# A four-block gated transformer on one core: where the third block's gate input is normalised, turned and multiplied

### What is the reference?

```python
x = x + tanh(g_xattn[2]) * L2_xattn(ctx, ctx, layernorm(x), mask)      # 16 heads of 16: "narrow" attention
x = x + tanh(g_ffn[2])   * L2_ffn(layernorm(x))

def L2_ffn(x):
    logits = x @ gate_w                                # 8 experts
    top_val, top_id = max(logits), argmax(logits)
    xs = x * sigmoid(top_val)
    routed = (silu(xs @ rt_gate[e]) * (xs @ rt_up[e])) @ rt_down[e]      # e = top_id of each row
    return swiglu(x, sh_gate, sh_up, sh_down) + routed
```

### Which lines change?

The 16 tiles are fed as 8 pairs in the order 4, 6, 0, 2, 8, 10, 12, 14 (first tile of each pair). A pair's rows are normalised into `inner`, turned into one whole PSUM bank (6, 2, 3, 4, 5, 3, 4, 5), copied by one ScalarE instruction, and multiplied; the logits go to bank 0 in place of 7. Statistics are aggregated, and roots taken, by groups of four tiles: three groups inside the attention, the last behind it. Six pairs are normalised inside `dve_attention`. On TensorE two pairs are turned and multiplied ahead of the turn of the last tile's probabilities, one is turned ahead of the last outputs, and the others follow those; the outputs of pair 6 stand ahead of the turn of tile 15, no longer behind it. The constant tables (`pe_tables`, `dve_tables`), the order of experts and the triangle `earlier` are made inside the attention too.

```diff
 def pe_attention(...):
         for t in range(NT):
+            if feed and t == NT - 1:
+                of_pair(t)
             pe_turn_probabilities(pe, n, t)
...
+                if t < NT - 1:
+                    of_pair(t)
+                if t == NT - 2:
+                    pe_feed_turn(pe, 0)
+                    pe.wait_ge(p_kept, 3 * (g0 + t + 1))
+                    pe_feed_turn(pe, 1)
+                    for i in range(2):
+                        pe_feed_product(pe, i)
...
+        if feed:
+            pe_tables(pe)
         weigh(PAIRS - 1)
+        if feed:
+            pe_feed_turn(pe, 2)
+            pe.wait_ge(xt_fed, 2)
         outputs(PAIRS - 1)
+        if feed:
+            for i in range(3, FEED_PAIRS):
+                pe_feed_turn(pe, i)
+                pe_feed_product(pe, i - 1)
+            pe_feed_product(pe, FEED_PAIRS - 1)
 def act_attention(...):
+            if feed and t == NT - 2:
+                for i in range(2):
+                    act_feed_copy(act, i)
+        keep_outputs(PAIRS - 1)
+        if feed:
+            for i in range(2, FEED_PAIRS):
+                act_feed_copy(act, i)
 def dve_attention(...):
+                    if feed and t >= NT - 2:
+                        if t == NT - 2:
+                            for g in range(2):
+                                dve_root(dve, None, g * TG, (g + 1) * TG)
+                        dve_feed_rows(dve, t - NT + 2)
...
+        if feed:
+            dve_feed_rows(dve, 2)
+        for u in range(PAIRS - 3 if biased else PAIRS - 2, PAIRS):
+            for t in range(2 * u, 2 * u + 2):
+                if t >= NT - 4:
+                    residual(t)
+                statistics(t)
+            if feed and u == PAIRS - 3:
+                dve_feed_rows(dve, 3)
+            elif feed and u == PAIRS - 2:
+                dve_root(dve, None, 2 * TG, 3 * TG)
+                dve_feed_rows(dve, 4)
+                dve_feed_rows(dve, 5)
+                dve_tables(dve)
+    FEED = (4, 6, 0, 2, 8, 10, 12, 14)
+    FEED_PAIRS = len(FEED)
+    FEED_BANKS = (6, 2, 3, 4, 5, 3, 4, 5)
+    def pe_feed_turn(pe, i):
+        pe.wait_ge(rows_fed, i + 1)
+        if i >= 5:
+            pe.wait_ge(xt_fed, i - 2)
+        for n in range(2):
+            ins = turn(pe, inner[:, FEED[i] + n, :], psum[:, FEED_BANKS[i], n * D:(n + 1) * D])
+        ins.then_inc(xt_turned, 1)
+    def act_feed_copy(act, i):
+        act.wait_ge(xt_turned, i + 1)
+        act.copy(xnT[:, :, FEED[i] * P:(FEED[i] + 2) * P].rearrange("p k (n c) -> p k n c", n=2),
+                 psum[:, FEED_BANKS[i], :].rearrange("p (n k c) -> p k n c", n=2, k=KD)).then_inc(xt_fed, 1)
+    def dve_feed_rows(dve, i):
+        for t in range(FEED[i], FEED[i] + 2):
+            ins = normalise(dve, inner[:, t, :], x, t)
+        ins.then_inc(rows_fed, 1)
 def pool_shared_head(pool):
+        def after(t):
+            if t in (8, 12, 15):
+                g = (8, 12, 15).index(t)
+                pool_root(pool, 1e-5, g * TG, (g + 1) * TG)
+            if t == 12:
+                pool_order(pool)
+                pool.affine_select(out=earlier, ...)
+        pool_attention(pool, 5, shared_bo, after)
 def dve_best_expert(dve):
-        dve_aggregate(dve)
-        dve_root(dve)
-        dve_feed_input(dve, x, lambda: dve_tables(dve))
+        dve_root(dve, None, 3 * TG, NT)
+        for i in range(FEED_PAIRS - 2, FEED_PAIRS):
+            dve_feed_rows(dve, i)
```

More of the change, by code:

```diff
@@ L651, in weighed_bank, with pe_attention @@
         return psum[:, 7 if u < PAIRS - 1 else 1, :]
-    def pe_attention(pe, n, wo, w_query=None, at_end=None):
+    def pe_attention(pe, n, wo, w_query=None, feed=False):
         g0, pair0 = NT * n, PAIRS * (n - 5)
@@ L725, in pe_attention @@
         for t in range(NT):
+            if feed and t == NT - 1:
+                of_pair(t)
             pe_turn_probabilities(pe, n, t)
-            if w_query is None:
+            if feed:
                 if t + 2 < NT:
@@ L731, in pe_attention @@
                     turn_tile(t + 3)
-                of_pair(t)
+                if t < NT - 1:
[6 more added lines that the diff above has]
+                        pe_feed_product(pe, i)
             else:
@@ L740, in pe_attention, with act_attention @@
                     project(t + 3)
+        if feed:
+            pe_tables(pe)
         weigh(PAIRS - 1)
-        if at_end:
-            at_end()
+        if feed:
+            pe_feed_turn(pe, 2)
+            pe.wait_ge(xt_fed, 2)
         outputs(PAIRS - 1)
[L746 to L750, removed]
+        if feed:
[3 more added lines that the diff above has]
+            pe_feed_product(pe, FEED_PAIRS - 1)
+    def act_attention(act, n, scale, q_bias=None, feed=False):
         g0 = NT * n
@@ L765, in keep_outputs @@
         def keep_outputs(u):
-            act_keep_outputs(act, n, u)
+            act.wait_ge(weighed, g0 + 2 * u + 2)
+            act.copy(outT[:, :, :].rearrange("p g c -> p (g c)"), weighed_bank(u)).then_inc(outputs_kept, 1)
         def keep_probabilities(t):
@@ L802, in act_attention, with dve_attention @@
                 keep_query(t + 3)
-        if not outputs_later:
-            keep_outputs(PAIRS - 1)
-    def dve_attention(dve, n, biased, gate, before, after=None):
+            if feed and t == NT - 2:
[5 more added lines that the diff above has]
+                act_feed_copy(act, i)
+    def dve_attention(dve, n, biased, gate, before, after, feed=False):
         g0, pair0 = NT * n, PAIRS * (n - 5)
@@ L819, in statistics @@
             vs()
-            if after:
-                after(t)
+            after(t)
         for t in range(NT):
@@ L1510, in sp_decoder, with pe_feed_product @@
                 sp.dma_start(WqT, wq4[layer + 1]).then_inc(wq_landed, 16)
+    FEED = (4, 6, 0, 2, 8, 10, 12, 14)
+    FEED_PAIRS = len(FEED)
+    FEED_BANKS = (6, 2, 3, 4, 5, 3, 4, 5)
     def gate_out():
[L1515 to L1519, removed]
+        return psum[:, 0, 0:NT * E].rearrange("p (t e) -> p t e", e=E)
+    def pe_feed_turn(pe, i):
[5 more added lines that the diff above has]
+        ins.then_inc(xt_turned, 1)
+    def pe_feed_product(pe, i):
+        if i == 0:
+            pe.wait_ge(router_landed, 16)
+        pe.wait_ge(xt_fed, i + 1)
+        for t in range(FEED[i], FEED[i] + 2):
             for k in range(KD):
@@ L1522, in product @@
                                 start=(k == 0), stop=(k == KD - 1))
[L1523 to L1549, removed]
+        if i == FEED_PAIRS - 1:
+            ins.then_inc(logits_made, 1)
+    def act_feed_copy(act, i):
[3 more added lines that the diff above has]
+    def dve_feed_rows(dve, i):
+        for t in range(FEED[i], FEED[i] + 2):
+            ins = normalise(dve, inner[:, t, :], x, t)
+        ins.then_inc(rows_fed, 1)
     rows_fed, xt_turned, xt_fed = sem("rows_fed"), sem("xt_turned"), sem("xt_fed")
@@ L1805, in pe_shared_head @@
         pe.wait_ge(acc_added, NG * (LAYERS + E))
-        pe_attention(pe, 5, woT)
+        pe_attention(pe, 5, woT, feed=True)
     def act_shared_head(act):
-        act_attention(act, 5, 1.0 / 16.0)
+        act_attention(act, 5, 1.0 / 16.0, feed=True)
     def dve_shared_head(dve):
@@ L1814, in before, with after @@
                 dve_root(dve, None, 3 * TG, NT)
-        dve_attention(dve, 5, True, tanh_g[:, 2:3], before)
+        def after(t):
+            if t % TG == TG - 1:
+                dve_aggregate(dve, t - TG + 1, t + 1)
+        dve_attention(dve, 5, True, tanh_g[:, 2:3], before, after, feed=True)
     def pool_shared_head(pool):
-        pool_attention(pool, 5, shared_bo)
+        def after(t):
+            if t in (8, 12, 15):
[3 more added lines that the diff above has]
+                pool_order(pool)
+                pool.affine_select(out=earlier, in_=ones[:, :], compare_op=ALU.is_ge, fill=0.0, base=-1,
+                                   pattern=[[1, P]], channel_multiplier=-1).then_inc(const_made, 1)
+        pool_attention(pool, 5, shared_bo, after)
     SROW = prep[:, 4096:]
@@ L1891, in pe_tables @@
         pe.wait_ge(const_made, 5)
-        pe.wait_ge(rows_fed, 1)
+        pe.wait_ge(xt_fed, 1)
         pe.matmul(psum[:, 6, 0:P], ones[:, :], earlier, start=True, stop=True)
@@ L2016, in pool_routed @@
         total, base = TOTALS[r], sum(TOTALS[:r])
-        if r == 0:
-            pool.affine_select(out=earlier, in_=ones[:, :], compare_op=ALU.is_ge, fill=0.0, base=-1,
-                               pattern=[[1, P]], channel_multiplier=-1).then_inc(const_made, 1)
         def fetch_weights(c):
@@ L2320, in pe_best_expert @@
     def pe_best_expert(pe):
-        pe_tables(pe)
-        pe.wait_ge(router_landed, 16)
-        pe_feed_input(pe)
         pe_counts(pe, 0, wide[:, 0])
@@ L2328, in act_best_expert @@
     def act_best_expert(act):
-        act_feed_input(act)
         act.wait_ge(gating_product, 2)
@@ L2337, in dve_best_expert @@
         best = wide[:, 0]
-        dve_aggregate(dve)
```

(11 more changed lines are left out.)

### What does the profiler show before the change?

The page is one execution under the profiler, slowest core; times in us unless marked ns, Lnnn a source line. Parts: engine busy times, 40 slices in busy tenths (PEclk is TensorE's granted clock), DMA queues, the critical chain, the costliest instruction groups (busy, mean ns, idle before and its releaser), DMA issues.

```text
span 3365.8 us, 39094 instructions
## 1 busy us (share of the span) xinstructions
PE 3081.7 (92%) x14866; PEld 2105.6 (63%) x14866; DVE 1853.1 (55%) x3026; ACT 1186.8 (35%) x2206; POOL 630.0 (19%) x958
## 2 busy tenths in 40 slices
PE   7989899999999999999999999779978699995996
PEld 5667767677767766776666666455646444453664
DVE  5986788558756865783211003853237565664113
ACT  4433323542353245322221222421224245552332
POOL 1306301000100010002000000320434331111453
PEclk9999999999999999999999999879989899996998
DMA  5100100010001001000100000003640011012633
GB/s 136 60 1 1 53 1 1 13 65 1 1 28 51 1 1 52 26 1 1 38 26 13 13 0 19 1 5 106 246 135 1 26 38 37 30 39 80 222 121 107
DMA packets 85392, 150.98 MB, mean 45 GB/s; under 512 B 26357, under 2 KB 62743, under 8 KB 80471
## 3 DMA queue, kind: packets, MB, share of 16 engines
q1 hardware_dynamic: 70327, 77.15, 7.4%
q0 software_dynamic: 14880, 71.33, 6.1%
HBM read 173.14 MB, written 17.56 MB: 57 GB/s over the span
## 4 chain that ended last, share of the span: by engine, by line
PE 76%; DVE 11%; ACT 4%; issue 3%; DMA 3%; POOL 3%; SPq 0%; ACTq 0%; POOLq 0%; DVEq 0%
PE psum L391 10%; PE psum L414 9%; PE psum L1640 7%; PE psum L1628 7%; PE psum L1302 6%; PE psum L1314 6%; PE psum L2119 5%; PE psum L2140 3%; DVE row L2949 2%; PE psum L427 2%; PE psum L1000 2%; PE psum L381 2%; PE psum L2273 2%; POOL shared L871 2%; DMA L_results<-shared,prep 2%
## 5 line engine op out<-in xcount | busy, mean ns | idle before, releaser
L391 PE MATMUL psum<-Vt,shared 128*128 128x256 f32 (+1 forms) x1600 | 365.1, 383 | 12.9 <-ACT shared L552 12.0
L414 PE MATMUL psum<-Kt,xnTt 128*128 128x512 f32 (+1 forms) x960 | 343.9, 508 | 0.5 <-ACT xnTt L497 0.5
L391 PEld LDWEIGHTS psum<-Vt,shared 128*128 128x128 f32 (+1 forms) x1600 | 298.3, 190 | 68.4 <-issue 31.0
L414 PEld LDWEIGHTS psum<-Kt,xnTt 128*128 128x128 f32 x960 | 179.4, 189 | 158.6 <-issue 153.4
L2949 DVE TENSOR_REDUCE row<-psum 128x1 f32<-128x128 f32 (+7 forms) x256 | 187.7, 754 | 120.0 <-PE psum L2698 117.9
L1314 PEld LDWEIGHTS psum<-expert_w,prep 128*128 128x128 f32 x1024 | 194.6, 190 | 78.1 <-issue 57.9
L1314 PE MATMUL psum<-expert_w,prep 128*128 128x256 f32 x1024 | 240.8, 379 | 0.0
L1302 PE MATMUL psum<-weights,expert_w 128*128 128x512 f32 x512 | 240.3, 593 | 0.0
L2838 ACT ACTIVATE prep<-psum 128x512 f32<-128x512 f32 (+3 forms) x384 | 171.1, 490 | 141.9 <-PE psum L2720 141.4
L1202 DVE SCALAR_TENSOR_TENSOR bias<-Kt,small,bias 128x1232 f32<-128x1232 f32 x96 | 149.2, 1554 | 129.7 <-ACT Kt L1186 128.5
L588 DVE TENSOR_REDUCE row<-shared 128x16 f32<-128x1232 f32 x112 | 160.7, 1434 | 101.9 <-ACT shared L506 70.4
(11 more groups left out here) (403 smaller groups left out, 5906.2 us busy)
## 6 DMA issues: line engine op xcount, KB each, us to landing
expert_w<-in_L_xattn_Wf SPq DMA_DIRECT2D x16, 512.0 KB, 5.6
weights<-q_parts SPq DMA_DIRECT2D x32, 144.0 KB
weights<-k_parts SPq DMA_DIRECT2D x96, 48.0 KB
weights<-in_L_xattn_Wk SPq DMA_DIRECT2D x4, 1024.0 KB, 5.0
weights<-in_L_xattn_Wv SPq DMA_DIRECT2D x4, 1024.0 KB, 7.1
weights<-in_L_xattn_Wq SPq DMA_DIRECT2D x4, 1024.0 KB, 5.5
weights<-in_L_xattn_Wo SPq DMA_DIRECT2D x4, 1024.0 KB, 5.4
weights<-in_L_ffn_w SPq DMA_DIRECT2D x8, 512.0 KB, 4.6
```

The lines of the kernel that those rows point to most:

```text
L391: ins = pe.matmul(o_bank(t), probT[0:rows, t % 2, c, :], Vt[0:rows, t // TB, c, :], start=(c == 0), stop=(c == CH - 1))
L414: ins = pe.matmul(flat[:, par * 3 * BANK + at:par * 3 * BANK + at + cols], xnTt[:, par, k, :], Kt[:, t // TB, k, src:src + cols], start=(k ...
```

### How fast was the old version?

| | |
|---|---|
| median of three runs | 3372.87 us (3367.98 to 3376.18) |
| profiled execution, its own time | 3367.07 us |
| its span | 3365.8 us |
| mean granted TensorE clock | 0.963 |
| TensorE busy (matmul) | 3081.7 us (92%) |
| VectorE busy | 1853.1 us (55%) |
| ScalarE busy | 1186.8 us (35%) |
| GpSimd busy | 630.0 us (19%) |

### What was expected?

A serial chain at the seam between the third block's attention and experts, not TensorE's work, was taken as the bound: 28.6 us becoming 8.6. With -20 + 2.5 - 1.5 = -19 us, 3354 us was predicted, range 3346 to 3363.

### Did it help?

The kernel needs nearly the same time, 0.4% less.

| | before | with the change |
|---|---|---|
| median | 3372.53 us (8 runs, 3367.98 to 3378.88) | 3360.4 us (8 runs, 3355.7 to 3364.52) |
| ratio, 95% interval | | 0.996 (0.9949 to 0.9972) |
| profiled execution: own time, span | 3367.07, 3365.8 us | 3361.59, 3360.1 us |
| mean granted TensorE clock | 0.963 | 0.959 |

The kernel became 12.1 us faster; the interval says 9.4 to 17.2 us. 3354 us was forecast, a gain of 19.

The account below looks back on a forecast made before the run.

Parts of the forecast that it names:

- Statistics and aggregation take 2.2 us, the root 2.4: Behind the last outputs: four tiles' statistics and aggregation about 2.2 us, the four-column root with its small steps about 2.4 us.
- The last two pairs take 4 us: After the last root: normalising two pairs, and turning, copying and multiplying the last of them, estimated at 4 us.
- A full clock gives 1.5 us back in the experts: At the experts' start: TensorE idles less beforehand, so a full clock instead of 0.58 in the first 4 us saves 1.5 us.
- The last outputs come about 2 us later, and VectorE's rows delay tiles 14 and 15 by 0.5 us: In the attention's end: TensorE's earlier feeding delays last outputs about 2 us; VectorE's rows between shift and sum cost about 0.5 us.
- Pairs 2 to 5 fit into the time in which the roots are awaited: Behind the last outputs: feeding pairs 2 to 5 fits into the wait for the roots, within 8.6 us in place of 28.6.
- The sum: Whole kernel: -20 us at the seam, +2.5 us of delays, -1.5 us from the experts' clock, giving -19 us.
- The strongest way to the other side: Clock at 0.50 before last outputs and over the experts' first 22 us of products; about 3376 us, slower by over 0.2% 0.03.

### Why was the prediction right in direction and too large?

**The main cause.** The kernel before aggregated all statistics and took one root for sixteen tiles behind the attention, then fed the tiles to the gate one by one: 28.6 us from the last outputs' first addition to the logits, with TensorE idle for 8.2 us and then at a granted clock of 0.50 (1.2 GHz). With the change 11.4 us remain, because twelve of the sixteen tiles have their root early and, but for one product, are turned and multiplied in waits and ahead of the last outputs. The whole seam, counted from GpSimd's multiplication of the last tile's probabilities to the shared expert's first second product (a product of its second layer of weights), went from 53.7 to 39.2 us. That this is the cause, and not the pairing, was shown by undoing it: with pairs kept, but all of them behind the last outputs, the kernel took 3360.93 us, as fast as the change (3360.4); with the same pairs behind one root of sixteen tiles it took 3371.64 us, no faster than before (ratio 0.9999, interval 0.9986 to 1.0011). 10.7 us lie between these two. From that multiplication to the logits the second takes 11.8 us longer in the traces: 8.5 us are TensorE's empty wait for the one root, and 3.3 us come from more pairs at the granted clock of 0.50.

**"Statistics and aggregation take 2.2 us, the root 2.4".** Right within 0.2 us: 2.2 us (2238.30 to 2240.51) and 2.6 us to the first normalised row.

**"The last two pairs take 4 us" (from the first row normalised behind the last root to the logits).** Missed, and the step that failed, together with the clock below: 6.64 us. A product of pair 5 (1.00 us) stood between the last two turns. The clock fell to 0.50 at about 2245 us, so the last two products took 3.23 us, where the products of the first two pairs took 1.92 at 1.00. Without the product of pair 5 and at 1.00 the rows give 3.9 us, an estimate: 0.79 to the first turn, 0.66 and 0.49 for two turns, 1.92 for the products. So the 4 us had left out the order in TensorE's stream and the clock. Moving pair 5's product forward took only 0.4 us off in one execution, where the clock fell sooner still.

**"A full clock gives 1.5 us back in the experts".** Missed in sign: the first expert products took 0.7 us more, not less, because the clock was at 0.50 for their first 4.1 us (until 2258.6 us), and before only for their first 2.8. The forecast took TensorE's idle wait for the root as what lowers the clock. But with eight products of 128x512 put into that wait in the kernel before, which left 1.3 us of it, the clock fell as the fourth tile was turned all the same, and that kernel took 3367.53 us (ratio to the kernel before 0.9983). With one product of the changed kernel moved forward, it fell right behind 4 us in which TensorE was busy for all 4.00. In the kernel before, turning and multiplying by eight columns kept TensorE's rows full, 15.76 of 16 us, at 0.50; with sixteen products ahead of them the same instructions ran at 1.00 for 10 us. What lowers the clock at this seam stays open, and no run here separates turns from eight-column products. The Trainium skill, "TensorE: Matmul & The Clock Gate", Part 4, says that the full clock doesn't engage for turns in TensorE's transpose mode. Here the measurement decides otherwise: four turns took 0.63 us at a granted clock of 1.00 and 1.09 at 0.50.

**"The last outputs come about 2 us later, and VectorE's rows delay tiles 14 and 15 by 0.5 us".** The first was right: +2.0 us. The second was not: from tile 13's multiplication by the reciprocal to tile 14's it is 7.36 us before and 7.35 after, from tile 14's to tile 15's 7.41 and 7.42, as the rows are normalised while VectorE would wait for the exponential.

**"Pairs 2 to 5 fit into the time in which the roots are awaited".** Missed by one product: from 2238.04 to 2242.0 us pairs 3 to 5 were turned and pairs 2 to 4 multiplied. There was room for the product of pair 5, as TensorE then stood idle for 1.9 us, but in its stream that product stands behind the turn of pair 6, which waits for the last root.

**The sum.** Forecast 20 - 2.5 + 1.5 = 19 us. In the two traces the seam gives 17.15 - 2.0 - 0.7 = 14.45 us. The medians give 12.1 us, and their interval of 9.4 to 17.2 contains the 14.45; the rest isn't bound to any part of the change by what was measured. The spans of the two profiled executions differ by 5.7 us only: the changed kernel came to the seam 5.0 us later and took 3.7 us longer behind it, where its mean granted clock was 0.91 against 0.93 (from 2290 us on). With the single executions of either kernel spread over some 9 to 11 us, one pair of them can't price the change.

**The strongest way to the other side** was a clock falling to 0.50 already before the last outputs and staying there through the experts. It did stand at 0.50 for 3.4 us ahead of the last outputs (from 2227.9 us), but it had done so in the kernel before as well (from 2223.0 us). The long fall came later than before, counted from GpSimd's multiplication for the last tile (20.6 us behind it against 17.4), and was shorter, 13.7 us in place of 30.7.

### What carries over to other kernels?

At a seam where statistics of all tiles gate the next stage, split the small serial chain by groups, so that only the last group's root is behind the last output, and put what the earlier groups allow into the wait for it. Larger steps alone brought nothing here (3371.64 us against 3373.22 for the kernel before in the same runs). Price a tail of small TensorE work at the lower clock unless rows at that very place show the higher one, and forecast the order in TensorE's stream too: a ready product between two awaited turns is part of the tail.

### What did the runs show of the hardware?

- TensorE busy without a gap can stand at half the clock: 15.76 us busy in 16 at 0.50 before, 19.82 in 20 at 0.50 with one root and pairs. A pair was 1.28 us at 1.00 and 2.46 us at 0.50.
- The same turns and eight-column products stood at either level, in one profiled execution each: behind 7.0 us of 128x512 products the clock fell after some 2 us of them, behind 13.9 us after 10 us (0.95 from 2247 to 2258 us), and in the kernel before, without such products, all of them stood at 0.50.
- One fp32 product instruction in the kernel's text stands as two rows of TensorE: sixteen of 128x512 were 32 rows and took 13.9 us.
- The main instruction of GpSimd's inverse root goes by columns: 2.94 us for sixteen and 1.05 us for four. VectorE's normalising of two tiles beside GpSimd's multiplication was once 2.58 us where 0.72 is usual (in the changed kernel at 2224.17 us), off the path that sets the end.
